# The attention's turned output copied out of PSUM by ScalarE, its reciprocal on VectorE, its multiply on GpSimd

**Profiler page.** How to read it: one execution, slowest core, us unless ns; L and a number is a source line. 1 busy time by engine, 2 the same in 40 slices (tenths; PEclk the granted TensorE clock), 3 DMA queues, 4 the chain that set the end, 5 groups by cost and what they waited for, 6 DMA issues and landing times. The chain is left out here.

```text
span 853.2 us, 31534 instructions
## 1 busy us (share of the span) xinstructions
PE 773.9 (91%) x11590; PEld 468.1 (55%) x11590; DVE 708.5 (83%) x995; ACT 628.7 (74%) x1173; POOL 288.3 (34%) x421
## 2 busy tenths in 40 slices
PE   4999938999999999999999999999989718999994
PEld 1768912444444444444444444444438616999994
DVE  5875866998999999999999999999924895888883
ACT  3676613888888888888888888888883745766662
POOL 5540000013333343311334235441101514677762
PEclk9999966999999999999999999999998858999998
DMA  6245983444555545435555457554205534555550
GB/s 182 75 132 133 382 285 94 103 129 134 139 131 134 137 139 139 127 103 129 142 140 142 124 142 179 147 137 103 56 3 203 181 109 87 122 133 125 137 115 10
DMA packets 90040, 114.46 MB, mean 134 GB/s; under 512 B 40347, under 2 KB 57017, under 8 KB 88450
## 3 DMA queue, kind: packets, MB, share of 16 engines
q1 hardware_dynamic: 79248, 80.35, 35.2%
q0 software_dynamic: 9424, 26.44, 11.8%
q10 hardware_dynamic: 1314, 6.96, 2.1%
HBM read 77.38 MB, written 33.19 MB: 130 GB/s over the span
## 5 line engine op out<-in xcount | busy, mean ns | idle before, releaser
L928 DVE TENSOR_REDUCE neg_max<-max_ps 128x1 f16<-128x1024 f32 x384 | 452.3, 1221 | 36.2 <-PE max_ps L769 29.1
L911 ACT ACTIVATE probs<-ring_ps 128x512 f32<-128x512 f32 x768 | 413.6, 597 | 66.1 <-PE ring_ps L803 56.1
L803 PE MATMUL ring_ps<-q_side,k_side 113*32 113x512 f16 x3072 | 239.3, 383 | 4.9 <-ACT probs L911 1.7
L815 PE MATMUL out_ps<-probs,values 128*32 128x256 f32 x3072 | 199.4, 379 | 0.2 <-ACT probs L911 0.2
L769 PE MATMUL max_ps<-k_side,q_side 48*128 48x256 f16 x1536 | 136.4, 278 | 17.4 <-ACT ident L886 9.2
L815 PEld LDWEIGHTS out_ps<-probs,values 128*32 128x32 f32 x3072 | 92.4, 110 | 70.0 <-ACT probs L911 0.7
L660 POOL COPY max_copies<-neg_max 128x32 f16<-128x32 f16 x48 | 10.2, 212 | 338.6 <-DVE neg_max L928 338.6
L803 PEld LDWEIGHTS ring_ps<-q_side,k_side 113*32 113x32 f16 x3072 | 73.6, 94 | 87.3 <-ACT probs L911 33.9
L769 PEld LDWEIGHTS max_ps<-k_side,q_side 48*128 48x128 f16 x1536 | 48.2, 95 | 123.1 <-issue 77.9
L1452 PE MATMUL hid_ps<-slot_t,w_top 128*118 128x128 f16 x312 | 68.5, 219 | 0.6 <-DVE w_top L1552 0.4
L1456 PE MATMUL hid_ps<-slot_t,w_tail 128*118 128x128 f16 x312 | 68.3, 219 | 0.0
(11 more groups left out here) (237 smaller groups left out, 1283.5 us busy)
## 6 DMA issues: line engine op xcount, KB each, us to landing
q_side<-rel_split SPq DMA_DIRECT2D x384, 64.0 KB, 2.4
q_side<-qk_split SPq DMA_DIRECT2D x192, 64.0 KB, 2.5
rel_split<-expert_weights ACTq DMA_DIRECT2D x6, 1024.0 KB, 4.9
rel_split<-expert_weights SPq DMA_DIRECT2D x6, 1024.0 KB, 6.0
q_side<-qk_split SPq DMA_DIRECT2D x48, 128.0 KB, 2.8
k_side<-qk_split SPq DMA_DIRECT2D x144, 32.0 KB, 1.8
token_rows<-tn_parts SPq DMA_DIRECT2D x8, 512.0 KB, 3.7
expert_weights<-in_w_t POOLq DMA_DIRECT2D x32, 117.2 KB, 3.1
```

Of the source, the lines that this page charges most:

```text
L803: last = nc.tensor.matmul(ring_ps[turn_of(k) % BANKS][at:at + COLS, :], k_side[slot(s)][:, tile * P + at:tile * P + at + COLS], queries, s ...
L815: last = nc.tensor.matmul(out_ps[quarter * 2 * HD:(quarter + 1) * 2 * HD, :], values[j][:, tile, :], probs[:, u % 2 * GROUP + 2 * i + quar ...
L911: nc.scalar.activation(probs[:, u % 2 * GROUP + i, :], ring_ps[turn_of(k) % BANKS][:], ACT.Exp).then_inc(exp_done, 1)
L928: nc.vector.tensor_reduce(neg_max[:, j % 2, t:t + 1], max_ps[t % 2][:], AX, ALU.max, negate=True).then_inc(tile_max, 1)
```

**Old kernel.**

- median of three runs: 852.59 us (849.96 to 853.0)
- profiled execution: 855.03 us, span 853.2 us
- TensorE matmul busy: 773.9 us, 91%
- VectorE busy: 708.5 us, 83%
- ScalarE busy: 628.7 us, 74%
- GpSimd busy: 288.3 us, 34%
- attention's steps: about 155 to 641 us of the span
- one step in the middle (410.45 to 420.78 us): 10.33 us
- granted TensorE clock, 190 to 600 us: 1.00

**Computes.**

```python
q, k, v = ...                      # (B*HEADS, N, HD) = (48, 1024, 16)
attn = softmax(einsum('bnd,bmd->bnm', q * scale, k) + bias, axis=-1)
out = einsum('bnm,bmd->bnd', attn, v)
out = out.reshape(b, heads, n, hd).transpose(0, 2, 1, 3).reshape(b, n, dim)
out = out @ proj_w.T + proj_b
```

**Modification.** The turned output is copied by one ScalarE instruction from PSUM to the new SBUF buffer `raw_out` (two slots), in the last quarter of the step, ahead of the exponential of block 12. VectorE takes the reciprocal from that copy at the end of the step. GpSimd does the multiply from the copy one head later. TensorE's wait for the ring's bank is now on the copy.

```diff
-        recip = sb("recip", [P, KT])
+        recip = sb("recip", [P, 2, QUARTERS, 2])
+        raw_out = sb("raw_out", [P, 2, 2, QUARTERS, VW])
...
# GpSimd
+            def normalize(n, at, j):
+
+                pool.wait_ge(recip_done, n + 1)
+                by_tile = raw_out[:, j % 2].rearrange("p b q c -> p q b c")
+                dst = g.att_sb[:, j * KT:(j + 1) * KT, bass.ds(HD * at, HD)].rearrange("p (q b) d -> p q b d", b=2)
+                by = recip[:, j % 2].rearrange("p q (b o) -> p q b o", o=1).broadcast_to([P, QUARTERS, 2, HD])
+                nc.gpsimd.tensor_tensor(dst, by_tile[:, :, :, 0:HD], by, ALU.mult).then_inc(att_done, 1)
...
+                if s.before(2):
+                    normalize(s.n - 2, head(s, -2), slot(s, -2))
...
+            normalize(BH - 2, HEADS - 1, B - 2)
+            normalize(BH - 1, HEADS - 1, B - 1)
...
# TensorE, bank_free
                     if at == TURNED_AT and s.before(1 + back):
-                        return pe.wait_ge(att_done, s.n - back)
+                        return pe.wait_ge(turned_copied, s.n - back)
...
# ScalarE
+            def copy_turned(n, j, reused):
+
+                act.wait_ge(turned, n + 1)
+                if reused:
+
+                    act.wait_ge(att_done, n - 1)
+                nc.scalar.activation(raw_out[:, j % 2], turned_ps, ACT.Copy).then_inc(turned_copied, 1)
...
                         k = GROUP * u + i
+                        if u == PAIR_TILES - 1 and i == 0 and s.before(1):
+                            copy_turned(s.n - 1, slot(s, -1), s.before(3))
...
             copy_out(BH - 1, True)
+            copy_turned(BH - 1, B - 1, True)
...
# VectorE
-            def normalize(n, at, j, reused):
-                dve.wait_ge(turned, n + 1)
-                by_tile = turned_ps.rearrange("p b q c -> p q b c")
+            def invert(n, j, reused):
+
+                dve.wait_ge(turned_copied, n + 1)
                 if reused:
-                    dve.wait_ge(att_done, n)
-                nc.vector.reciprocal(recip[:].rearrange("p (q b) -> p q b", b=2), by_tile[:, :, :, HD]).then_inc(recip_done, 1)
-                dve.wait_ge(recip_done, n + 1)
-                dst = g.att_sb[:, j * KT:(j + 1) * KT, bass.ds(HD * at, HD)].rearrange("p (q b) d -> p q b d", b=2)
-                by = recip[:].rearrange("p (q b o) -> p q b o", b=2, o=1).broadcast_to([P, QUARTERS, 2, HD])
-                nc.vector.tensor_tensor(dst, by_tile[:, :, :, 0:HD], by, ALU.mult).then_inc(att_done, 1)
+                    dve.wait_ge(att_done, n - 1)
+                nc.vector.reciprocal(recip[:, j % 2], raw_out[:, j % 2, :, :, HD].rearrange("p b q -> p q b")).then_inc(recip_done, 1)
...
-                    if u == 2 and s.before(1):
-                        normalize(s.n - 1, head(s, -1), slot(s, -1), s.before(2))
+                if s.before(1):
+                    invert(s.n - 1, slot(s, -1), s.before(3))
...
-            normalize(BH - 1, HEADS - 1, B - 1, True)
+            invert(BH - 1, B - 1, True)
```

More of the change, by code:

```diff
@@ L594, in attention @@
         out_copied, turned = sem("out_copied"), sem("out_turned")
-        recip_done, att_done, turn = sem("recip_done"), sem("att_done"), sem("max_turn")
+        turned_copied, recip_done, att_done, turn = sem("turned_copied"), sem("recip_done"), sem("att_done"), sem("max_turn")
         LEAD = 2
```

**Effect.** Change in run time: +0.96%.

The changed kernel took 859.19 us (median of 7 executions, 855.3 to 860.6), the kernel before in the same comparison 851.69 us: a ratio of 1.0096, 95% interval 1.0073 to 1.0119. It is slower by about 7.5 us (6.2 to 10.1 us by the interval). The prediction was 849.7 us, range 845.0 to 854.0. The two executions that were profiled don't stand equally in their scatter: the one of the kernel before took 855.03 us, 3.3 us above its median, that of the changed kernel 859.59 us, 0.4 us above its own.

A forecast was written before the change was run, and what follows sets the result against it. VectorE was taken to come closest to setting the attention's 10.33 us a head. 0.08 us x 46 heads gives 3.7 us off, the last head's chain adds 0.8 us: net 2.9 us less, 849.7 us, range 845.0 to 854.0.

The forecast's parts named there:

- the term for the end: At the attention's end: the last head's chain now runs through three engines and adds an estimated 0.8 us.
- an engine with room: In the attention: GpSimd, which takes over the multiply, was said to have room; no size was given.
- VectorE's normalization: In each attention head: hidden behind TensorE all but 0.08 us, so moving it saves 3.7 us over 46 heads.
- ScalarE's copy: In each head: about 0.27 us ahead of an exponential that had waited 0.45 us; most of it fits there.
- the reciprocal's 0.20 us: In each head: the moved reciprocal (198 ns) is absorbed by VectorE's following wait of 0.23 us.
- The rival that was named: In each head: reciprocal delays reductions, TensorE waits 0.2 us, 5.5 us added, 858.9 us; slower by over 0.5%: chance 0.16.

**Why the prediction was wrong.**

**The main cause.** The change made GpSimd the last engine to work in the attention's block, and GpSimd's drain at the block's end took 7.71 us (7.25 us in the kernel before; the other engines' took 0.2 to 0.4 us). Before the change GpSimd's ran from 623.8 to 631 us, under other engines' work. In the changed kernel it begins with the last multiply at 637.7 us, and no engine computes from the multiply's end at 638.1 us to 645.6 us. With the last two multiplies given to VectorE and all else of the change kept, the kernel took 849.9 us, 0.9994 of the kernel before; with one 0.17 us memset of GpSimd held back to the block's end and nothing of the change, the kernel before took 860.8 us, 1.0137 of itself. With all 48 multiplies on GpSimd and a second drain placed ahead of the last two, it took 849.3 us, 0.9989.

**The step that failed** is the term for the end: that the last head's chain through three engines adds 0.8 us. The prediction gave no row for this estimate, and no run shows it. From the end of the last turning matmuls to the next block it went from 0.86 to 8.58 us, so the term was 7.7 us. The hand-overs themselves cost less than the 0.8 us: from those matmuls to the end of the multiply it is 0.58 us before and 1.06 us after, 0.5 us more. What was left out is GpSimd's drain between its last instruction and the block's end. The trace of before showed it: GpSimd's last memset started at 623.47 us, and the drain behind it has a row of 7,251 ns. It was read as idle time of an engine with room. In the steps GpSimd did have room (0.40 us a head); at the end it had not.

**TensorE's clock behind the block's end.** TensorE had run at a granted clock of 1.00 (190 to 600 us, both kernels). Its clock behind the block's end, in stretches of 4 us (PE, PEld, DVE, ACT, POOL busy, granted clock, DMA share, GB/s), before:

```profile
641.50:645.50 4.00, 3.51 (x24) 3.26 (x25) 1.65 (x8) 1.08 (x2) 2.34 (x1) 0.76 0.67 222
645.50:649.50 4.00, 4.00 (x16) 3.96 (x15) 1.19 (x4) 2.68 (x4) 0.00 (x0) 0.50 1.04 408
```

and after:

```profile
645.60:649.60 4.00, 3.94 (x21) 3.91 (x22) 1.08 (x3) 1.19 (x2) 2.34 (x1) 0.50 0.72 236
649.60:653.60 4.00, 4.00 (x16) 3.93 (x16) 1.70 (x7) 2.67 (x4) 0.00 (x0) 0.50 1.03 406
```

The changed kernel starts the block at 0.50, the kernel before falls to it within the first 4 us. From the next block's start to the end it is 212.1 us instead of 211.7. That the 8.6 us without a matmul made this difference isn't shown: with the second drain added TensorE had waited only 1.4 us, and it too started at 0.50 and took 212.1 us from there, and of two profiles of the kernel before with DMAs added to the next block, both behind a wait of 0.9 us, one kept 1.00 and took 209.3 us, the other fell and took 212.4 us. So 0.4 us lies within what this stretch scatters by.

**What was right: the steps.** The forecast was that VectorE's normalization was hidden behind TensorE's matmuls but for 0.08 us a head, 3.7 us in all. A step went from 10.33 to 10.37 us down to 10.27 or 10.28, which is 0.07 to 0.08 us. Where the normalization had held VectorE for 0.63 us it now waits 0.44 us for TensorE. ScalarE's copy fitted too: 0.28 us in front of a stretch that had waited 0.45 us. One detail was not as forecast: the reciprocal's 0.20 us was to be taken from VectorE's next wait, but that wait stayed (0.27 us, it was 0.23 us); room for it came from the multiply that had gone, and VectorE's waits in a step grew from 0.23 to 0.71 us.

The total of 3.9 us that the two profiles show for 44 steps (457.6 to 453.7 us) agrees with the forecast in part by chance. In four profiles with the old loop these steps took 456.4 to 457.6 us, in four with the changed loop 453.7 to 456.8 us; the means differ by 2.3 us.

**The rival that was named** had the right time by chance. It said that the reciprocal in its new place would delay the next reductions, that TensorE would wait 0.2 us more for their buffer, and that this would lengthen the step, for 858.9 us; 859.2 us was measured. A part of it is there: from 200 to 600 us TensorE's weight loads waited 34.6 us for VectorE's maxima, 21.6 us before. But the steps became shorter, so it was absorbed. A time that agrees isn't a cause that agrees.

**What stays open.** From the two traces, -3.9 us in the steps, 7.7 us at the block's end and 0.4 us behind it give 4.2 us more; the spans differ by 4.5 us. The medians differ by 7.5 us (6.2 to 10.1), mostly because the profiled execution of the kernel before was 3.3 us above its median and that of the changed kernel only 0.4 us. With the mean gain of 2.3 us in the steps, 7.7 us at the block's end leave 5.4 us, still 0.8 us below the interval; this rest isn't placed. Single executions of one and the same loop differ, mostly in some of the early steps, by 1.4 to 2.5 us in all with the loop before and by 1.6 to 4.6 us with the changed one, and why wasn't settled. With the last two multiplies on VectorE the ratio was 0.9994 (0.9968 to 1.0021), with a drain added early 0.9989 (0.9965 to 1.0014): neither resolves the steps' gain in the kernel's time.

**What to carry to other kernels.**

When work is moved to an engine that is idle, look at the end of the block as well as at the steps: which engine is now the last, and how long its drain behind its last instruction takes. GpSimd could take 46 of the 48 multiplies without harm and was a bad place for the last two, because its drain behind 88 DMAs took 7.25 us. Keep its last instruction well ahead of the block's end (18 us in the kernel before), or have it drain once before it waits for its last work: with the drain that was added behind the last DMA the next block began 0.32 us behind the last multiply.

The same thing stands in the kernel before at another place. Its last block ends with GpSimd's drain of 6.42 us, which begins 3 us after the other engines' drains are over:

```profile
L1367 DVEq DRAIN  x1: 392/392/392, 843.0 to 843.0; - x1
L1367 POOLq DRAIN  x1: 6423/6423/6423, 846.6 to 846.6; - x1
```

From 846.6 us to the end of the span at 853.2 us no engine computes, and the changed kernel's last block ends the same way (6.43 us, from 851.1 us), so these 6.4 us are in the kernel's time before and after the change. No run tried to hide them.

**What the hardware showed that wasn't expected.**

In these runs the length of GpSimd's drain followed the number of DMAs that it had issued since the drain before: 7.25 us behind 88 DMAs and 6.42 us behind 78 indirect ones, 0.082 us each in both; 24 DMAs of 6 KB added to a block with none, landed some 35 us before the drain, added 1.66 us, 0.07 us each, and one of 145 KB added 0.08 us. Whether the DMAs or their packets count isn't separated: the queue of GpSimd's DMAs had 4,736 packets for the 88, 4,368 for the 78, 768 for the 24 and 48 for the one. A drain right behind a first one, with two multiplies between, took 0.52 us, 0.41 us of which was the multiply. In the kernel's first block 8 DMAs go with a drain of 5.6 us; that drain's row begins at 54.0 us, while the DMAs are still being issued (the last at 55.6 us), so it holds other things too, which weren't separated. What GpSimd does in a drain, these runs don't show.
